# Attention on transposed scores, with the row maximum from a separate pass and the row sums from a matmul with ones

## The diff under test

The scores are made transposed: keys on the partitions, 256 queries in the free dimension, two heads to a bank of 512 columns. A step makes four such banks. The row maximum of the softmax, which now would lie across partitions, comes from a separate pass: PE multiplies rounded q and k (one f16 part, 32 rows, row-tiled by heads) in the natural layout, in two phases: the first with the difference of the two halves of the keys, which ScalarE puts through Relu, the second with the second half, which DVE adds and reduces. The maxima go through small DMAs into one extra row of q_cat, so that the score product subtracts them. The exponential has no bias then. For every second bank ScalarE writes it back in place and DVE multiplies it by the transposed adjacency on its way to SBUF; for the others ScalarE writes SBUF and Pool multiplies in place. The transposes and their copies are gone. The row sums come from a matmul of the probabilities with a matrix of ones, beside the product with v, and DVE takes their reciprocal. The adjacency for the three attentions is read in a transposed layout; for layer 2 it is made into a factor by ScalarE and Pool.

```diff
-LAG = 3
+STEPS = 4 * GROUPS
+LAG = 2
+LEAD = 7
...
     def attention(a):
+        for r in range(LAST_STEP + 1):
+            if r < STEPS:
+                for e in range(4 * r, 4 * r + 4):
+                    ring.add((a, "S", e), "act" if e % 2 else "dve")
...
+    def phases(batch):
+
+        both = [(pair, batch + LEAD - pair) for pair in range(2)]
+        return [(pair, phase // 2, phase % 2) for pair, phase in both if 0 <= phase < 2 * TILE_KEYS]
+
+    def phase_of(batch, second):
+
+        return next(((pair, tile_key) for pair, tile_key, of in phases(batch) if of == second), (None, None))
+
+    def nat_bank(tile_key, j):
+
+        if tile_key >= 2:
+            return bank_sc[:, j, :]
+        return bank_tr[:, j, :] if j < 3 else bank_o[:, :]
+
+    def of_tile(a, tile_key, pair):
+
...
+    def sp_shift(sp, a, tile_key):
+
+        group, n = tile_key // 2, tile_key % 2
+        q, g, start = group // 2, group % 2, (2 * (group // 2) + n) * P
+        sp.wait_ge(v_shift, TILE_KEYS * a + tile_key + 1)
+        for j in range(HG):
+            sp.dma_start(q_cat[96:97, HG * g + j, start:start + P], shift[:, group % 2, HG * n + j:HG * n + j + 1]
+                         ).then_inc(shift_in[group % 2], 16)
 
...
@@ gpsimd
+            def masked(a, e):
+
+                wait_mask(pool, a, e)
+                pool.wait_ge(turn_free["act"], turn.nth[turn.index[(a, "S", e)]])
+                whole = probs_slot(e)
+                pool.tensor_tensor(whole, whole, mask_of(a, e), ALU.mult).then_inc(p_probs, 1)
...
@@ tensor
-            def scores(a, u):
...
+            def scores(a, e):
+
+                group, q, g, kt, hp = part(e)
+                key = (a, "S", e)
+                if e == 0:
+                    if a == 0:
+                        pe.wait_ge(soul_in, 32)
+                if e in (0, 16):
 
                     pe.wait_ge(cat_in[g], 16 * (CAT_DMAS_FIRST[g] + a * STACK_DMAS))
+                if e % 16 == 0:
+
+                    pe.wait_ge(shift_in[group % 2], 128 * (a * GROUPS // 2 + group // 2 + 1))
+                turn.wait_free(pe, key, turn_free)
+                for j in range(2):
+                    h = HG * g + 2 * hp + j
+                    last = pe.matmul(bank_tr[:, turn.bank(key), j * QUERIES:(j + 1) * QUERIES],
+                                     k_cat[0:QK_ROWS[a], h, kt * P:(kt + 1) * P],
+                                     q_cat[0:QK_ROWS[a], h, q * QUERIES:(q + 1) * QUERIES], start=True, stop=True)
+                last.then_inc(pe_turn, 1)
+
+            def natural(a, batch):
...
+                def keys(rows, g, second):
+                    return parts[rows, 1, 0, g, HALF:N] if second else key_steps[rows, g, :]
+
+                for pair, tile_key, second in todo:
+                    g, tile = tile_key // 2 % 2, 2 * (tile_key // 4) + tile_key % 2
+                    for j in (2 * pair, 2 * pair + 1):
+                        rows_j = slice(32 * j, 32 * j + 32)
+                        last = pe.matmul(nat_bank(tile_key, j), parts[rows_j, 0, 0, g, tile * P:(tile + 1) * P],
+                                         keys(rows_j, g, second), start=True, stop=a > 0)
+                if a == 0:
+                    for pair, tile_key, second in todo:
+                        for j in (2 * pair, 2 * pair + 1):
+                            rows_j = slice(32 * j, 32 * j + 32)
+                            soul = soul_hi[rows_j, HALF:N] if second else soul_step[rows_j, :]
+                            last = pe.matmul(nat_bank(tile_key, j), select[rows_j, :], soul, start=False, stop=True)
+                last.then_inc(pe_nat, 1)
+
+            def weighted(a, r):
+
+                group, g = r // 4, r // 4 % 2
+                pe.wait_ge(p_probs, a * 2 * STEPS + 2 * r + 2)
+                pe.wait_ge(turn_free["dve"], turn.nth[turn.index[(a, "S", 4 * r + 2)]])
+                if r == 0:
                     pe.wait_ge(dense_free["dve"], dense.nth[dense.index[(STACK[a], "v", 3)]])
-                if u >= 2:
-
-                    pe.wait_ge(v_low, v_low_before[a] + u - 1)
-                for h2 in range(2):
-                    last = pe.matmul(bank_sc[:, 2 * (u % 2) + h2, :], q_cat[0:ROWS, h, tile * P:(tile + 1) * P],
-                                     k_cat[0:ROWS, h, h2 * HALF:(h2 + 1) * HALF], start=True, stop=True)
-                last.then_inc(pe_scores, 1)
+                if r % 4 == 0 and a * GROUPS + group:
+
+                    pe.wait_ge(v_o, a * GROUPS + group)
+                for kt in (2 * (r % 4), 2 * (r % 4) + 1):
+                    for j in range(HG):
+                        h = HG * g + j
+                        pe.matmul(bank_o[32 * j:32 * j + 32, 0:QUERIES], v_sb[:, kt, h * HD:(h + 1) * HD],
+                                  probs_slot(16 * group + 2 * kt + j // 2)[:, j % 2, :],
+                                  start=(kt == 0), stop=(kt == NT - 1), skip_group_check=True)
+                    for j in range(HG):
+                        last = pe.matmul(bank_o[32 * j:32 * j + 32, QUERIES:2 * QUERIES], ones[:, :],
+                                         probs_slot(16 * group + 2 * kt + j // 2)[:, j % 2, :],
+                                         start=False, stop=(kt == NT - 1), skip_group_check=True)
+                last.then_inc(pe_pv, 1)
 
             def attention(a, meanwhile):
-                    if 0 <= u < UNITS:
-
-                        pe.wait_ge(a_exp, exps_before[a] + u + 1)
-                        turn_probs((a, "P", u), probs[:, u % PROBS, :], u)
-                    if s + 1 < UNITS:
-                        scores(a, s + 1)
...
+                for r in range(LAST_STEP + 1):
+                    if r < STEPS:
+                        for e in range(4 * r, 4 * r + 4):
+                            scores(a, e)
...
+                    if 0 <= r - LAG < STEPS:
+                        weighted(a, r - LAG)
+                    if 0 <= r and r in BATCHES:
+                        natural(a, r)
...
@@ scalar
+            def distance(a, batch, k):
+
+                pair, tile_key = phase_of(batch, 0)
+                if pair is None:
+                    return
+                if k == 0:
+                    act.wait_ge(pe_nat, a * len(BATCHES) + batch + LEAD + 1)
+                    if tile_key:
+                        act.wait_ge(v_max, of_tile(a, tile_key - 1, pair))
+                j = 2 * pair + k
+                act.activation(distances[:, j, :], nat_bank(tile_key, j), ACT.Relu).then_inc(a_relu, 1)
+
+            def both_distances(a, batch):
+
+                for k in range(2):
+                    distance(a, batch, k)
+
+            def exps(a, e):
+
+                key = (a, "S", e)
+                act.wait_ge(pe_turn, turn.filled(key))
+                bank = bank_tr[:, turn.bank(key), :]
+                if e % 2:
+                    wait_slot(act, a, e)
+                    act.activation(probs_slot(e), bank.rearrange("p (j q) -> p j q", j=2), ACT.Exp
+                                   ).then_inc(turn_free["act"], 1)
+                    act.activation(bank, bank, ACT.Exp).then_inc(a_scores, 1)
...
+                        exps(a, 4 * r)
+                        distance(a, r - 1, 0)
+                        exps(a, 4 * r + 1)
+                        distance(a, r - 1, 1)
+                        exps(a, 4 * r + 2)
+                        exps(a, 4 * r + 3)
...
@@ vector
+            def key_step(a, g):
+
+                layer = STACK[a]
+                pieces = [i for i in range(8) if QK[layer][i][:2] == (g, 1)]
+                dve.wait_ge(a_hi, max(dense.hi_done[layer, "qk", i] for i in pieces))
+                keys = parts[:, 1, 0, g, :]
+                dve.tensor_tensor(key_steps[:, g, :], keys[:, 0:HALF], keys[:, HALF:N], ALU.subtract
+                                  ).then_inc(v_steps, 1)
+
+            def maximum(a, batch, k):
+
+                pair, tile_key = phase_of(batch, 1)
+                if pair is None:
+                    return
+                if k == 0:
+                    dve.wait_ge(pe_nat, a * len(BATCHES) + batch + LEAD + 1)
+                group, n, j = tile_key // 2, tile_key % 2, 2 * pair + k
+                dve.tensor_tensor_reduce(distances[:, j, :], nat_bank(tile_key, j), distances[:, j, :], -1.0 / SHIFT,
+                                         BIG, ALU.add, ALU.min, minus_max[:, group % 2, HG * n + j:HG * n + j + 1]
+                                         ).then_inc(v_max, 1)
+                if j == HG - 1:
+                    shifted(a, tile_key)
+
+            def shifted(a, tile_key):
+
+                group, n = tile_key // 2, tile_key % 2
+                at = slice(HG * n, HG * n + HG)
+                if group >= 2 or a:
+                    dve.wait_ge(shift_in[group % 2], 128 * (a * GROUPS // 2 + group // 2))
+                dve.wait_ge(v_max, of_tile(a, tile_key, 1))
+                if a == 0:
```

(169 more changed lines are left out.)

567 lines of the change are left out of this document (275 added, 292 removed).

## The computation

```python
# layer 0
scores = einsum('bihd,bjhd->bhij', Q, K) / sqrt(hd) + (a[:, :, None] + c[:, None, :] + b_g + log(adj + EPS))[:, None]
out = einsum('bhij,bjhd->bihd', softmax(scores), V) + x
# layer 2
logits = einsum('bhnd,bhmd->bhnm', q, k) / sqrt(Hd) + (2.0 * adj - 1.0)
weights = softmax(logits) * (0.25 + 0.75 * adj)
weights = weights / maximum(weights.sum(-1), 1e-06)
hidden = hidden + (weights @ v) @ Wo + bo        # then a feed-forward part
# layer 3
logits = einsum('bhqd,bhkd->bhqk', q, k) / sqrt(DK) + log(clip(adj, ADJ_MIN))
out = (softmax(logits) @ v) @ Wo.T + bo          # then layer norm of x + out
```

## Where the time went without the edit

| | |
|---|---|
| time, median of 3 runs | 597.59 us (596.92 to 599.39) |
| profiled execution | 595.6 us, span 593.8 us on the slowest core |
| PE busy | 556.0 us (94%) |
| DVE busy | 482.6 us (81%) |
| ScalarE (ACT) busy | 447.4 us (75%) |
| Pool busy | 182.7 us (31%) |
| chain that ended last | PE 63%, DVE 12%, ACT 10%, issue 7%, DMA 5% |
| largest parts of that chain | PE transposes to bank_tr 25%, PE product with v to bank_o 14%, PE scores 11% |

### One profiled run, no edit

The page is one execution under the profiler, slowest core; times in us unless marked ns, Lnnn a source line. Parts: engine busy times, 40 slices in busy tenths (PEclk is TensorE's granted clock), DMA queues, the critical chain, the costliest instruction groups (busy, mean ns, idle before and its releaser), DMA issues.

```text
span 593.8 us, 11759 instructions; the slowest of 8 cores (588.3 to 593.8 us)
## 1 busy us (share of the span) xinstructions
PE 556.0 (94%) x4538; PEld 375.7 (63%) x4538; DVE 482.6 (81%) x900; ACT 447.4 (75%) x773; POOL 182.7 (31%) x136
## 2 busy tenths in 40 slices
PE   6988999999997998889999999899997899999994
PEld 4555666666676874566676666556865566667662
DVE  4689999999759977699989998573267998998986
ACT  4479999998735545599989898495156998998970
POOL 1022827262533417844445230220150030300001
PEclk8889999999999998799999999999997999999999
DMA  8895403030202324712020200200057020200002
GB/s 235 231 272 193 132 11 125 19 108 20 72 1 85 128 72 124 191 42 72 1 72 2 64 9 10 64 1 1 1 146 208 1 73 1 72 2 1 3 1 71
DMA packets 21222, 43.62 MB, mean 73 GB/s; under 512 B 2224, under 2 KB 9136, under 8 KB 20912
## 3 DMA queue, kind: packets, MB, share of 16 engines
q1 hardware_dynamic: 21168, 42.89, 24.7%
HBM read 35.54 MB, written 7.34 MB: 72 GB/s over the span
## 4 chain that ended last, share of the span: by engine, by line
PE 63%; DVE 12%; ACT 10%; issue 7%; DMA 5%; SPq 1%; POOL 1%; DVEq 0%; POOLq 0%; ACTq 0%
PE bank_tr L800 25%; PE bank_o L828 14%; PE bank_sc L791 11%; PE bank_sc L454 10%; ACT probs L1071 4%; DVE probs L1193 3%; DMA spill<-pt 2%; DVE pt L1247 2%; ACT pt L1038 2%; PE bank_tr L864 2%; DVE probs L1409 2%; DMA k_cat<-spill 1%; DMA pt<-in_x_cols 1%; ACT pt L499 1%; ACT pt L500 1%
## 5 line engine op out<-in xcount | busy, mean ns | idle before, releaser
L1193 DVE CUSTOM_DVE_ANT_0 probs<-bank_sc,ring_adj 128x1024 f32<-128x1024 f32 x192 | 232.7, 1215 | 6.0 <-PE bank_sc L791 6.0
L1071 ACT ACTIVATE probs<-probs,low_units 128x1024 f32<-128x1024 f32 x192 | 220.7, 1149 | 22.0 <-DVE low_units L1193 19.6
L800 PE MATMUL bank_tr<-ident,probs 128*128 128x128 f32 x1600 | 223.4, 280 | 8.3 <-ACT probs L1134 3.3
L800 PEld LDWEIGHTS bank_tr<-ident,probs 128*128 128x128 f32 x1600 | 183.7, 143 | 70.3 <-issue 32.2
L1247 DVE COPY pt<-bank_tr 128x512 f32<-128x512 f32 x192 | 132.0, 688 | 30.1 <-PE bank_tr L800 27.3
L1038 ACT ACTIVATE pt<-bank_tr 128x512 f32<-128x512 f32 x208 | 122.3, 592 | 23.9 <-PE bank_tr L800 22.9
L791 PE MATMUL bank_sc<-k_cat,q_cat 96*128 96x512 f16 x384 | 117.8, 390 | 10.7 <-DMA k_cat<-spill 6.3
L828 PE MATMUL bank_o<-pt,v_sb 128*32 128x256 f32 x1536 | 101.5, 385 | 1.7 <-ACT pt L1038 1.7
L828 PEld LDWEIGHTS bank_o<-pt,v_sb 128*32 128x32 f32 x1536 | 40.9, 109 | 54.2 <-issue 34.8
L791 PEld LDWEIGHTS bank_sc<-k_cat,q_cat 96*128 96x128 f16 x384 | 37.4, 100 | 19.0 <-DVE low_units L1193 7.4
L676 POOL TENSOR_SCALAR ring_adj<-ring_adj 128x1024 f32<-128x1024 f32 x8 | 22.0, 2766 | 69.8 <-DMA ring_adj<-in_adj 69.8
(11 more groups left out here) (111 smaller groups left out, 565.4 us busy)
## 6 DMA issues: line engine op xcount, KB each, us to landing
ring_adj<-in_adj SPq DMA_DIRECT2D x32, 512.0 KB, 5.2
staged<-in_w_late SPq DMA_DIRECT2D x15, 256.0 KB, 2.8
spill<-pt SPq DMA_DIRECT2D x12, 256.0 KB, 3.7
k_cat<-spill SPq DMA_DIRECT2D x12, 256.0 KB, 6.5
spill<-pt SPq DMA_DIRECT2D x6, 512.0 KB, 7.2
q_cat<-spill SPq DMA_DIRECT2D x18, 128.0 KB, 4.0
q_cat<-spill SPq DMA_DIRECT2D x9, 256.0 KB, 4.6
k_cat<-spill SPq DMA_DIRECT2D x12, 128.0 KB, 3.8
```

The lines of the kernel that those rows point to most:

```text
L800: last = pe.transpose(bank_tr[:, turn.bank((*key, i)), q * P:(q + 1) * P], src[:, (4 * i + q) * P:(4 * i + q + 1) * P], ident[:, :])
L1071: act.activation(probs[:, s % PROBS, :], probs[:, s % PROBS, :], ACT.Exp, scale=-1.0, bias=low_units[:, s % PROBS:s % PROBS + 1], accum_ou ...
L1193: dve.tensor_tensor_reduce(probs[:, u % PROBS, :], bank_sc[:, 2 * (u % 2):2 * (u % 2) + 2, :], ring_adj[:, tile % 4, :], -1.0, BIG, ALU.ad ...
```

## A guess before measuring

The prediction took a loop through three score banks to bound the attention: 4.4 us a step against 4.1, 29 us more over 96 steps; 12 us longer heads and some 12 us shorter drains offset, giving 626 us, range 588 to 664.

## Measured

Run time went up by 30.7%.

The changed kernel takes 782.26 us (780.66 to 783.61) against 598.49 us for the kernel before on the same chip; the ratio is 1.307, 95% interval 1.301 to 1.312. Slower was forecast, but the time lies 118 us above the top of the range.

The account below looks back on a forecast made before the run.

Parts of the forecast that it names:

- Throughput sums: Attention step of two units: busy time added per engine, PE the most at 3.8 us, giving about 3.8 us a step.
- The figure to beat: Attention of the kernel before: 39 units from 80 to 160 us at 2.05 us each, so 4.1 us per two units.
- A loop closes through the banks: Attention step: reuse of three score banks makes PE wait; 4.6 us, or 4.1 if records overstate PE; taken as 4.4.
- The heads get 4 us longer each and the drains give 12 back: Stage starts wait for first maxima and their transfers, 12 us in all; shorter stage ends return some 12.
- The step that failed: Attention total: 0.3 us more in each of 96 steps, 29 us in all, with no term for borders between groups.
- The clock was taken for a matter of heads: Clock: a granted 0.70 was cited only at the second attention's start, within 4 us more per stage start.
- The rival that spoke for faster: Attention step closes in 3.8 us because column-tiled f32 products overlap better than their records; 585 us; chance of faster 0.24.

## Review

### Why the direction was right and the size wrong

The main cause: the changed kernel is held by chains of waits between engines that work in order, none of which is short of throughput, and there are two that take turns. One is a loop in each step through three score banks. The other is a chain at each border between groups of four steps: it starts with a long reciprocal on DVE and carries the row maxima from DVE to the queries' extra row. With the block of products split, the transfers left out and the reciprocal replaced by a constant, the kernel took 648.9 us in place of 782.3: 133 of the 184 us lost. From there, putting back the block alone made 704.0 us (55 more), putting back the transfers alone 726.2 us (77 more). Starting from the change, each removal alone gave only 16 to 25 us, because what was left still held the group. So none of the three has one price: splitting the block gave 25, 34 or 55 us, leaving out the transfers 16, 56 or 77, replacing the reciprocal 22, 31 or 62, the more the fewer of the others were left. The reciprocal was never put back alone.

- **Throughput sums would give about 3.8 us a step, so the change doesn't fail for lack of an engine's time.** Right. PE's busy time rose by 9.5 us only (556.0 to 565.5), and with all three removals the third attention's scores ran from 512.5 to 633.4 us, 120.9 us or 3.8 us a step, where the kernel before takes 124.2.

- **The figure to beat is 4.1 us for two units of the kernel before.** Misread. The 39 units were divided into the whole stretch from 80 to 160 us, but the last of that attention's units had its bias pass at 153.9 us. Over whole attentions a unit took 1.91, 1.98 and 1.98 us, so two took 3.8 to 4.0. Over 96 steps that is 18 us which the sum did not count.

- **A loop closes through the banks: exponential, DVE multiply, fourth score product, block of products, maximum pass, next score product; 4.6 us by its rows, taken as 4.4.** Right in mechanism and in the length of a turn. The trace shows this very chain at 4.38 us in the second and third attention and at 4.6 us in the first, which has four more matmuls in its maximum pass. Its price of 29 us was too small. With the transfers left out and the reciprocal replaced, but the block whole, the kernel still took 704.0 us, 78 above the forecast, and its three attentions 446 us in place of 369. Besides the 4.1, what the sum left out is PE's other work in the same chain: the output projection, 1.86 us, makes every second group of the second and third attention 19.5 us instead of 17.6.

- **The heads get 4 us longer each and the drains give 12 back, in all nothing.** Wrong size. The heads are what comes ahead of each attention's first score, the drains what follows its last. The first scores began at 57.8 us in place of 32.7; from the last scores of one attention to the first of the next it is now 114.8 and 87.1 us, where it was 89.4 and 80.8. That is 25 + 25 + 6 = 57 us, and the end is only 4 us shorter. With all three removals the first scores still began at 51.4 us. In the trace of the change DVE stood idle for 5.6 and 7.4 us for two adjacency tiles, which it works on ahead of its first multiply; the queue issues their transfers behind the first transfers of maxima, and the last of them took 12.3 us. With all three removals one such wait, of 6.2 us, was still there. This was read from the traces; it was not tried by itself.

- **The step that failed: the sum counted 96 equal steps and gave the borders between groups no cost.** The maxima's transfers were given a cost in the heads only; later groups were taken to get theirs for nothing. In the trace of the change the way from the end of a group's products to the scores of the group after next is 12.0 us, with 1.77 us of reciprocal at its start, 0.6 us of queue for each of four issues per set, and 5.05 us until a transfer of 0.2 KB has landed. The maxima are made two steps ahead of the scores that need them, and two loop turns are 8.8 us. So a group of the second and third attention lasts 20.4 to 22.6 us, where it lasts 17.6 to 19.5 with the transfers left out and the reciprocal replaced. Leaving out the transfers and the reciprocal together, with the block whole, took the kernel from 782.3 to 704.0 us; 56 of these 78 us lie in the attentions and 19 ahead of them. That is half of the 156 us between forecast and measurement; the other half, 78 us, was still there without them and lies in the terms above: the 4.1, the price of the loop, the heads.

- **The reciprocal of the row sums was in no term.** The kernel before takes reciprocals of 128x8 values in 0.2 us; here it is 128x256, 1.757 us, 24 times. A multiply and add of the same shape takes 0.42 us. Replacing it gave 22 us alone, 31 us with the block split (757.2 to 726.2), and 62 us once the transfers were out (765.9 to 704.0). The last is far more than its own 32 us saved on DVE (24 x 1.33): it stands in front of the multiply that the loop waits for, and PE's clock falls after the pause. The Trainium skill, "VectorE: DVE Perf Modes", section "First, the fixed hardware budget", tells that the reciprocal is an iterative divide with a repeat count of 8; the trace agrees that it is dearer than other operations, by a factor of 4 against the 0.42 us multiply and add of the same shape.

- **The clock was taken for a matter of heads.** The mean granted clock on the slowest core fell from 0.974 to 0.878. After a wait at a border eight records (four products) take 0.85 us in place of 0.43, at the level of 1.2 GHz instead of 2.4 (granted clock 0.57 from 398 to 402 us, where the slow block stands, and 1.00 from 402 to 406), and a whole block 3.4 us instead of 1.86. So a pause with the lower clock behind it costs about 1.5 us more than it lasts. The clock does not fall after every pause: after the border at 416.9 us the block took 1.86 us. The mean clock was back at 0.93 with all three removed, so the measured gains hold both the pauses and the clock after them.

- **What stays open.** With all three removed 50 us remain over the kernel before. By the times of the first and last scores they lie ahead of the first two attentions (19 and 17 us) and in these attentions themselves (138.2 and 135.6 us in place of 120.1 and 124.5), where Pool, with the weights and the factor from the adjacency to make beside its multiplies, stands in the chain in the second one. None of this was tried apart.

- **The rival that spoke for faster, a loop that closes in 3.8 us, did not come about as the kernel stood.** Its price of 585 us doesn't follow from its own figures either: 0.3 us less than 4.1 in 96 steps is 29 us, which gives about 569.

### What to carry to other kernels

Sums by engine tell what a step could cost; what it costs is the longest closed chain through buffers and in-order engines, so list what each buffer must see before it is used again and add up one turn, including the block of other work that an in-order engine does inside it. Do the same at every border of groups: a value that crosses engines and a queue needs its whole way (here 12.0 us) as lead, not a number of steps that looks ample. Where two chains take turns, removing one shows little; remove all, then put back one at a time. And take the step to beat from a stretch that lies wholly inside the stage: one that runs 6 us past its last unit makes each unit look longer.

### What the runs showed of the hardware that was not expected

- A transfer of 128 values of 2 bytes from a column to a row took a median of 4.9 us to land (2.7 at the least, 9.4 at the most), and each issue held the queue for 0.6 us. The kernel moved 21,553 packets without the 192 of them and 49,203 with them, for 43.87 and 43.95 MB. The Trainium skill, "DMA: Bandwidth & Descriptors", section "Anatomy of one DMA — SWDGE (gpsimd) path", states a fixed part of about 2.0 us whatever the size for transfers that take that path. These take another (SyncE issues them, and the profile counts them on its hardware queue); the trace agrees that size is not what costs, as 128 KB to the same tile landed in 3.7 us, but its number is more than twice the page's.
- The f32 reciprocal on DVE cost 1.757 us for 256 columns, 4.1 times a multiply and add of that shape (0.424 us).
- After PE had stood idle for 2.46 us at a border, its granted clock fell (0.57 on the mean from 398 to 402 us, over the block of products that followed) and then was full again; after a later border with the same 2.46 us idle it stayed at 1.00 (416 to 424 us).
